# A planner of all engines' instruction orders: a model of TensorE's granted clock, two durations for each step, one lead for each step

## The diff under test

No instruction's work changes; the inputs of the planner and its model do. `work` gives two durations for each part of each step, by kind, from a table `TIMES`: how long the engine is taken, and when its result can be read. On TensorE the clock is part of the model (`Array`): it has two levels, and the level of a stretch follows from how busy TensorE was in the stretch before. A DMA can start before TensorE's last reading of its target. The lead, one number for each engine, stage and kind, becomes one for each engine, kind and step. All numbers of the lead table are new. The diff is cut to its core; `TIMES` and `LEAD` are shown by a few of their lines.

```diff
+TIMES = {
+    "pe": {
+        "band": {"xT": (0.28, 0.44), "qk": (0.71, 0.87), "v0": (1.5, 1.66), "v1": (1.41, 1.56), "score": (0.86, 0.93), "nm": (0.12, 0.27), "S0": (1.82, 1.88), "S1": (1.13, 1.2), "V": (2.24, 2.31), "den": (0.23, 0.38), "rden": (0.12, 0.27), "scale": (0.21, 0.28), "out": (3.77, 3.84), "fp4t0": (0.37, 0.52), "fp4t2": (0.4, 0.55)},
+        "causal": {"xT": (0.27, 0.42), "ffn1": (1.14, 1.21), "ffn2": (0.56, 0.74), "down": (1.41, 1.58), "qk": (1.52, 1.68), "v": (0.72, 0.89), "score0": (0.87, 0.93), "score2": (0.65, 0.72), "nm": (0.12, 0.28), "S0": (0.87, 0.93), "S1": (0.65, 0.72), "V": (0.79, 0.86), "ctx0": (0.46, 0.63), "ctx1": (0.44, 0.6), "ctxT": (0.22, 0.38), "out": (0.6, 0.71)},
...
+    "sp": {
+        "causal": {"stack": (9.1, 13.3)},
+        "chunk": {"stack": (9.1, 13.3)},
+        "lowrank": {"stack": (9.1, 13.3)},
+        "end": {"res": (1.3, 3.2)},
+    },
+}
+ORDER_OF = {"cast": ("act", "pool"), "out": ("pe", "dve", "pool"), "res": ("dve", "pool", "sp")}
+
+
+def label(eng, kind, step):
+
+    name, i = step[0], step[-1] if len(step) > 1 else 0
+    if name in ("ffn", "hid", "quant", "xq", "ctx", "S") or name == "v" and kind == "band":
+        return f"{name}{i}"
+    if name == "score" and kind == "causal":
+        return "score0" if i < 2 else "score2"
+    if name == "fp4t":
+        return "fp4t2" if i == 2 else "fp4t0"
+    if name == "V" and eng == "act" and kind == "band":
+        return "V3" if i == GROUPS - 1 else "V"
+    return name
+
+
 def work(kind, step):
 
-    name, i = step[0], step[-1] if len(step) > 1 else 0
-    big, low, fp4 = kind == "band", kind == "lowrank", AHEAD[kind] == "ffn1"
-    first = step[-1] == 0
-    narrow = name == "S" and kind in ("band", "causal") and not first
-    return {
-        "st": [("dve", 1.0), ("pool", 0.85)],
...
-    }[name]
+    found = [(eng, *TIMES[eng][kind][label(eng, kind, step)]) for eng in ENGINES
+             if label(eng, kind, step) in TIMES[eng].get(kind, {})]
+    name = step[0]
+    if name == "V" and kind != "band" and step != LAST_V[kind]:
+        return found[:1]
+    if name == "sum":
+        return sorted(found, key=lambda w: ("dve", "pool").index(w[0]))
+    order = ORDER_OF.get(name)
+    return sorted(found, key=lambda w: order.index(w[0])) if order else found
 
 
-SETTLE = {"pe": 0.18, "act": 0.12, "dve": 0.1, "pool": 0.08, "sp": 4.0}
-WAKE = {"pe": 0.05, "act": 0.03, "dve": 0.03, "pool": 0.07, "sp": 0.1}
+WAKE = {"pe": 0.145, "act": 0.05, "dve": 0.06, "pool": 0.1, "sp": 0.05}
+WRITTEN = 5.6
...
 LEAD = {
     "pe": {
-        "tail": {"band": -0.181, "causal": 0.211, "chunk": -0.624, "lowrank": 30.842},
-        "finish": {"causal": 24.547, "chunk": -0.484, "lowrank": 0.317, "end": 0.071},
...
+        "band": {
+            "den": 12.74, "rden": -39.69, "scale.0": 25.23, "scale.1": 155.11, "scale.2": 123.97, "scale.3": 107.01,
+            "out": 6.53, "xT.False": -19.05, "qk.0": -89.03, "qk.1": 97.6, "qk.2": 26.36, "qk.3": 19.24, "qk.4": 4.96,
+            "qk.5": -3.24, "qk.6": -43.78, "qk.7": -39.7, "v.0": 6.0, "v.1": 37.67, "fp4t.0": 0.12, "fp4t.1": 85.48,
+            "fp4t.2": 43.6, "score.0": -47.08, "score.1": 14.72, "score.2": -48.16, "score.3": -24.59, "score.4": -57.79,
...
-PER_UNIT = 0.0348
+PER_UNIT = 0.01873
+
+
+def lead(eng, stage, kind, step):
+
...
-            for eng, time in work(UNITS[u][0], step):
+            for eng, *time in work(UNITS[u][0], step):
...
+class Array:
+
+
+    def __init__(self):
+        self.full, self.ends, self.busy, self.last, self.tail = False, WINDOW, 0.0, 0.0, 0.0
+
+    def next_window(self):
+        share = self.busy / WINDOW
+        self.full = share >= IDLE_SHARE if self.full else share >= BUSY_SHARE
+        self.busy, self.ends = 0.0, self.ends + WINDOW
+
+    def run(self, start, time, tail):
+        while self.ends <= start:
+            upto = min(self.tail, self.ends)
+            if upto > self.last:
+                self.busy, self.last = self.busy + (upto - self.last), upto
+            self.last = max(self.last, self.ends)
+            self.next_window()
+        upto = min(self.tail, start)
+        if upto > self.last:
+            self.busy += upto - self.last
+        at, left = start, time
+        while True:
+            speed = 1.0 if self.full else 1.0 / SLOWED
+            need = left / speed
+            if at + need <= self.ends:
+                self.busy += need
+                at += need
+                break
+            self.busy += self.ends - at
+            left -= (self.ends - at) * speed
+            at = self.ends
+            self.next_window()
+        self.last, self.tail = at, at + tail * (1.0 if self.full else 1.5)
+        return at, self.tail
+
+
...
-    left = sum(len(q) for q in queues.values())
+    left, array = sum(len(q) for q in queues.values()), Array()
 
     while left:
         at = [0.0 if fill is None else done.get(released_by(*fill), UNKNOWN) for fill in held]
@@ -433,38 +579,43 @@
                 if key not in ready:
                     if any(w not in done for w in waits):
                         continue
-                    ready[key] = max((done[w] for w in waits), default=0.0) + WAKE[eng]
+                    ready[key] = max((done[w] for w in waits if (eng, w[2]) != ("sp", "pe")), default=0.0) + WAKE[eng]
                 start = max(ready[key], free[eng])
                 if eng == "pe" and step[0] in FRONT_FILLS + BACK_FILLS:
                     slot_at = narrow_at if narrow(UNITS[u][0], step) else wide_at
                     if slot_at == UNKNOWN or any(w not in done for w in opens[u, step]):
                         continue
                     start = max(start, slot_at + WAKE[eng])
-                rank = start + PER_UNIT * u - LEAD["pool" if eng == "sp" else eng][stage][UNITS[u][0]]
+                rank = start + PER_UNIT * u - lead("pool" if eng == "sp" else eng, stage, UNITS[u][0], step)
                 if best is None or rank < best[0]:
                     best = rank, start, key
             if best and (pick is None or best[1] < pick[1]):
                 pick = best
         _, start, key = pick
-        (stage, eng), (u, step, time, _) = key, queues[key][heads[key]]
+        (stage, eng), (u, step, time, waits) = key, queues[key][heads[key]]
         heads[key] += 1
         ready.pop(key, None)
         left -= 1
         if eng == "pe" and step[0] in FRONT_FILLS + BACK_FILLS:
             if narrow(UNITS[u][0], step):
-                free_now = [i for i in range(BANKS) if at[i] < UNKNOWN and at[i] + WAKE["pe"] <= start]
+                free_now = [i for i in range(BANKS) if at[i] < UNKNOWN and at[i] + WAKE["pe"] <= start + 1e-9]
                 first = max(free_now, key=lambda i: (at[i ^ 1], -i))
                 taken, sem = [first], SLOTS + first
             else:
                 first = min(range(0, BANKS, 2), key=lambda i: (max(at[i], at[i + 1]), i))
                 taken, sem = [first, first + 1], first // 2
-            waits = {held[i]: None for i in taken if held[i] is not None}
-            slots[u, step] = first, sem, counts[sem], tuple((slots[fill][1], slots[fill][2] + 1) for fill in waits)
+            fills = {held[i]: None for i in taken if held[i] is not None}
+            slots[u, step] = first, sem, counts[sem], tuple((slots[fill][1], slots[fill][2] + 1) for fill in fills)
             counts[sem] += 1
             for i in taken:
                 held[i] = u, step
-        free[eng] = start + time
-        done[u, step, eng] = start + time + SETTLE[eng]
+        if eng == "pe":
+            free[eng], done[u, step, eng] = array.run(start, time[0], time[1] - time[0])
+        else:
+            late = max((done[w] + WAKE["sp"] - (start + WRITTEN) for w in waits if (eng, w[2]) == ("sp", "pe")), default=0.0)
+            late = max(0.0, late)
+            free[eng] = start + time[0] + late
+            done[u, step, eng] = start + time[1] + late
         order[eng].append(("back" if stage in ("back", "tail") else "front", u, step))
     return order, slots, max(free.values())
```

More of the change, by code:

```diff
@@ L111, in tail_steps @@
     return [("ctx", 0), ("ctx", 1), ("ctxT",), ("out",)]
-def work(kind, step):
-    name, i = step[0], step[-1] if len(step) > 1 else 0
-    big, low, fp4 = kind == "band", kind == "lowrank", AHEAD[kind] == "ffn1"
-    first = step[-1] == 0
-    narrow = name == "S" and kind in ("band", "causal") and not first
-    return {
-        "st": [("dve", 1.0), ("pool", 0.85)],
[L122 to L157, removed]
-    }[name]
@@ new lines @@
+TIMES = {
[6 rows of a table added]
+    },
+    "act": {
[5 rows of a table added]
+    },
+    "dve": {
+        "band": {"st": (0.67, 0.75), "low": (0.33, 0.41), "sin": (0.79, 0.88), "sum": (0.98, 1.06), "score": (1.13, 1.21), "den": (1.22, 1.3), "scale": (0.59, 0.68), "out": (1.14, 1.23), "fp4q": (6.27, 6.35), "fp4t0": (0.99, 1.07), "fp4t2": (0.65, 0.73)},
```

(101 more changed lines are left out.)

## What the kernel has to compute

```python
x = x + _L0_attn_a_ref(_layernorm(x), ...)  # "band": 16 heads of 64, rope, window of 128 keys back
x = x + _L0_ffn_ref(_layernorm(x), ...)     # silu(gate) * up, int8 weights, 384 hidden
x = x + _L0_attn_b_ref(_layernorm(x), ...)  # "causal": 16 heads of 8, rope
x = x + _L0_ffn_ref(_layernorm(x), ...)
x = x + _L1_attn_a_ref(_layernorm(x), ...)  # "chunk": 16 heads of 8, rope, chunks of 64
x = x + _L1_ffn_ref(_layernorm(x), ...)     # fp4 quantisation of activations and weights, 352 hidden
x = x + _L1_attn_b_ref(_layernorm(x), ...)  # "lowrank": 16 heads, keys of rank 32
x = x + _L1_ffn_ref(_layernorm(x), ...)
```

## The kernel as it stood

| | |
|---|---|
| device time, median of 3 | 2103.52 us |
| span of the profiled execution | 2105.8 us |
| mean granted TensorE clock | 0.914 |
| VectorE busy | 1317.0 us (63%) |
| ScalarE busy | 906.8 us (43%) |
| GpSimd busy | 1134.2 us (54%) |
| chain that ended last | PE 52%, DVE 25%, POOL 7%, ACT 7%, issue 6%, DMA 2% |

### One profiled run, no edit

One profiled execution on the slowest core, in us unless ns is written; L12 is line 12 of the kernel. 1 busy time (PEld: TensorE's weight loads), 2 busy tenths in 40 slices (PEclk: granted clock), 3 DMA queues, 4 the chain that ended last, 5 costly groups with the idle time before them and its releaser, 6 DMA issues.

```text
span 2105.8 us, 51156 instructions
## 1 busy us (share of the span) xinstructions
PE 1728.7 (82%) x20493; PEld 1176.0 (56%) x20493; DVE 1317.0 (63%) x2753; ACT 906.8 (43%) x1559; POOL 1134.2 (54%) x1490
## 2 busy tenths in 40 slices
PE   3888888888888888789999998777777767778874
PEld 3455555555555555555555557766665545555553
DVE  4455666544444445465665566777877887777783
ACT  3444444444444444244444443333334534444551
POOL 5544454544444445443343345688987675555544
PEclk9899999988899999999999999989988997988896
DMA  4000000000000000133233322333333222222310
GB/s 144 1 1 1 1 2 1 1 1 2 1 1 1 1 1 1 31 86 67 62 76 69 69 61 62 78 77 85 79 84 77 61 46 53 57 58 66 66 39 8
DMA packets 167466, 88.44 MB, mean 42 GB/s; under 512 B 9394, under 2 KB 165811, under 8 KB 167235
## 3 DMA queue, kind: packets, MB, share of 16 engines
q1 hardware_dynamic: 167010, 84.65, 17.7%
q0 software_dynamic: 224, 0.54, 0.1%
HBM read 45.31 MB, written 39.85 MB: 40 GB/s over the span
## 4 chain that ended last, share of the span: by engine, by line
PE 52%; DVE 25%; POOL 7%; ACT 7%; issue 6%; DMA 2%; SPq 1%; DVEq 0%; POOLq 0%; ACTq 0%
PE slots L1398 38%; DVE nmx L1267 11%; PE ctx_ps L1398 10%; DVE sine_part L1306 4%; ACT probs L1153 3%; DVE rope_part L1317 2%; PE slots L1684 2%; DVE rope_part L1232 1%; PE slots L1464 1%; DMA band_r<-scratch 1%; ACT band_r L1064 1%; PE slots L1438 1%; DMA scratch<-parts 1%; DVE rope_part L1233 1%; ACT biased L1106 1%
## 5 line engine op out<-in xcount | busy, mean ns | idle before, releaser
L1267 DVE TENSOR_REDUCE nmx<-slots 128x8 f32<-128x1024 f32 (+2 forms) x352 | 413.8, 1218 | 204.7 <-PE slots L1398 202.1
L1153 ACT ACTIVATE probs<-slots 128x1024 f32<-128x1024 f32 (+1 forms) x416 | 359.3, 890 | 259.2 <-PE slots L1398 257.1
L1398 PE MATMUL slots<-band_r 64*64 64x64 bf16 (+4 forms) x5120 | 406.4, 271 | 57.9 <-DVE nmx L1267 26.4
L1398 PEld LDWEIGHTS slots<-band_r 64*128 64x128 bf16 (+2 forms) x5120 | 205.2, 127 | 238.5 <-issue 153.6
L1398 PE MATMUL ctx_ps<-probs,band_va 64*32 64x64 f32 (+4 forms) x5120 | 267.8, 311 | 13.1 <-ACT probs L1153 6.9
L1398 PE MATMUL slots<-mask,ident_bf 128*128 128x256 bf16 (+1 forms) x896 | 226.4, 336 | 61.1 <-DVEq L1310 26.8
L1033 POOL TENSOR_TENSOR rope_part<-biased,rope_band 128x512 f32<-128x512 f32 x128 | 163.3, 1276 | 150.6 <-ACT biased L1106 150.6
L1398 PE MATMUL slots<-nmT,pick 64*128 64x256 bf16 (+2 forms) x2560 | 218.2, 243 | 0.3 <-issue 0.3
L1398 PEld LDWEIGHTS ctx_ps<-probs,band_va 128*32 128x32 f32 (+2 forms) x5120 | 151.2, 118 | 99.6 <-issue 51.6
L1306 DVE SCALAR_TENSOR_TENSOR sine_part<-slots,bias_qk,rope_band 128x256 f32<-128x256 f32 x256 | 111.7, 478 | 127.8 <-ACT biased L1106 125.0
L1043 POOL TENSOR_TENSOR band_r<-rope_part 128x512 f32<-128x512 f32 x128 | 163.6, 1278 | 29.5 <-DVE rope_part L1317 12.6
(11 more groups left out here) (185 smaller groups left out, 3202.8 us busy)
## 6 DMA issues: line engine op xcount, KB each, us to landing
band_r<-scratch SPq DMA_DIRECT2D x192, 192.0 KB, 4.4
scratch<-parts SPq DMA_DIRECT2D x96, 192.0 KB, 2.2
scratch<-parts SPq DMA_DIRECT2D x96, 128.0 KB, 2.1
scratch<-parts SPq DMA_DIRECT2D x96, 64.0 KB, 1.8
x<-in_x SPq DMA_DIRECT2D x16, 128.0 KB, 4.8
out<-x SPq DMA_DIRECT2D x16, 128.0 KB, 1.9
band_r<-in_small SPq DMA_DIRECT2D x1, 640.0 KB, 9.0
band_r<-in_band_qk_a SPq DMA_DIRECT2D x1, 512.0 KB, 4.7
```

The costliest lines, as they stand in the source:

```text
L1153: nc.scalar.activation(probs[:, g % 2, step[2], :, 0:width], slot(u, step).rearrange("p (a n) -> p a n", a=2)[:, :, 0:width], ACT.Exp, sca ...
L1267: nc.vector.tensor_reduce(dst, src, axis=AX.X, op=ALU.max, negate=True).then_inc(free_sem(u, step), 1)
L1398: return nc.tensor.matmul(o, lhsT, rhs, start=start, stop=stop, skip_group_check=shared)
```

## Timing with the edit

Change in run time: -2.9%.

The changed kernel took 2041.8 us (median of four runs, 2040.13 to 2053.0) against 2107.56 us before: a ratio of 0.971, 95% interval 0.9676 to 0.9744. The span of the profiled execution fell from 2105.8 to 2038.2 us, by 67.6 us. Runs of one kernel differ: seven later runs of the kernel before took 2096.87 to 2114.7 us. So a stage that is a few us longer or shorter in one profile shows nothing by itself.

A forecast was written before the change was run, and what follows sets the result against it. TensorE, the longest engine, was busy for 1728.7 of 2105.8 us; better queue order would save about 45 us of idle time and about 10 us through the clock: 2103.5 - 55 = 2048 us, between 1985 and 2112 us.

The forecast's parts named there:

- An eighth of TensorE's idle time goes: Whole span: of TensorE's 377 us of idle time an eighth, about 45 us, goes through better queue order.
- The clock rises by 0.005: TensorE, whole span: some 20 us move from 1.2 to 2.4 GHz, giving back about 10 us of work.
- A little less waiting would also lift the clock: Band stage: TensorE busy 141 of 160 us at clock 0.90, so less waiting would raise the clock too.
- In the stretch from 1480 to 1640 us three engines share the limit: TensorE busy 121, VectorE 127, GpSimd 133 of 160 us; order wins only part of 39 us idle.
- The way to the other side: 64 units after the band stage: queues stand behind late heads, 32 us more, 2135 us; slower by over 0.5%: chance 0.15.
- The waits: TensorE's many short waits: 78 for row maxima (44.1 us), 27 for normalised input (29.2 us), 27 for split maxima (22.0 us).
- Waits of order, not of bandwidth: TensorE's listed waits, 44.1, 29.2 and 22.0 us, were said to come from queue order rather than bandwidth.

## Review

### Why the prediction came out right in the total, and where it missed

The main cause: in the band stage, the first sixteen units, the new leads give the four engines another order. TensorE has eight fills of PSUM with queries and keys in each of these units (the qk fills). It had made them in one block, and had stood idle between the steps of the chains that pass from engine to engine; now it makes the next unit's qk fills one or two at a time between these steps. In ten units this took 40.5 us of TensorE's idle time (62.5 to 22.0) and 33.1 us of its busy time, at a granted clock of 0.98 for 0.91 and the same 3931 matmuls. The stage ends 114.8 us earlier (883.0 to 768.2 us); the later stages give 47.2 us back. That the leads of the band units are enough for a gain of this size was shown by putting them alone into the kernel before, with its old durations and without a clock model: 2039.69 us, a ratio of 0.9693 (0.9655 to 0.9731), against 0.971 (0.9676 to 0.9744) for the whole change. It is another sum, though: there the band stage gains 78.8 us and the later stages lose 16.4 us.

**Forecast: 2048 us, faster.** Measured 2041.8 us, 6 us off. That it came so close is partly luck: the forecast is a gain of 55 us read from the whole span, and what happened is a gain of twice that in one stage and a loss in the others, which the sum has no term for.

**An eighth of TensorE's idle time goes, about 45 us.** It fell from 377.1 to 335.1 us, by 42 us. The size held as a sum of two that the prediction did not see: 65.0 us less in the band stage (883.0 - 744.2 = 138.8 us before, 768.2 - 694.4 = 73.8 us after) and 23.0 us more in the later stages.

**The clock rises by 0.005 and gives back 10 us.** In the profiled runs this term was too small. The mean clock rose by 0.010 and TensorE's busy time fell by 25.6 us, 49.8 us less in the band stage and 24.2 us more behind it. Over all runs the rise is nearer to the forecast: the median clock was 0.917 in fourteen later runs of the kernel before and 0.923 in the four of the changed one. In ten band units the clock went from 0.91 to 0.98, and busy time made up 33.1 of the 73.6 us won. "A little less waiting would also lift the clock" was the right mechanism, and nearly half of the gain there. One unit of the kernel before shows it: behind a pause of 2.31 us the granted clock was 0.70 for 5.6 us, and four score matmuls took 1.23 us; at a clock of 1.00 they took 0.70 us. The Trainium skill, in "TensorE: Matmul & The Clock Gate", "Part 1: The HAM clock gate", says that an activity monitor switches the array's clock between a half and a full rate by how busy the array has been lately. The trace agrees.

**In the stretch from 1480 to 1640 us three engines share the limit, and order can win only part of 39 us of idle time.** The step that failed is that order could only win there. The stretch belongs to the chunk stage, the third kind of attention, which lost 53.7 us (319.9 to 373.6); its clock fell from 0.89 to 0.83 and its idle time rose from 79.2 to 107.2 us. A part of this is some 260 matmuls that crossed from the causal stage ahead of it; the two stages together lost 54.4 us. With the new rules kept for the band stage and the old rules taken for all that follows, these two lost 24.3 us and the kernel took 2023.15 us, a ratio of 0.9624 (0.9587 to 0.9662), lower than that of the whole change. So the new order of the later kinds costs them about 30 us. Of the other 24 us, 10.0 stand in one longer wait for a DMA (21.6 us for 11.6); their cause stays open.

**The way to the other side: leads that fit the modelled run and not the chip, 32 us in the later units.** A loss of this kind came, and was outweighed by the band stage: 47.2 us behind the band stage, of which 23.0 us went when the later units kept the old rules. That a misfit of the model is the reason was not shown. What was shown is that the new leads of the later units depend on the durations they are planned with: the whole new table in the planner with the old durations and without the clock model took 2181.03 us (ratio 1.0379), with 534.4 us in the stage of the fourth kind (lowrank) for 436.2. With the clock taken out of the new model the kernel took 2078.55 us (0.9894), with the band stage at 771.9 us and 462.2 us in the lowrank stage for 432.1.

**The waits: 44.1 us for the row maxima, 29.2 us for the normalised input, 22.0 us for the split maxima.** The largest of the three did not move (42.1 us after); the other two fell by 14.8 and 19.2 us. The prediction passed over the second largest wait of the kernel before: 39.0 us for VectorE to give back the PSUM slots of the qk fills. It fell to 12.3 us, and in ten band units from 28.0 to 4.4 us, more than half of the idle time won there.

**Waits of order, not of bandwidth.** True in the band stage, where the order was all that changed. A rule that keeps the eight qk fills together on TensorE brought 94.2 us of idle time in ten units for 22.0, at a clock of 0.85, and 2273.03 us together; as the planner made the other engines' orders anew around the block, these are not the same waits as before the change. But spreading the fills is not enough. With the band leads on TensorE's queue alone, ScalarE, VectorE and GpSimd keeping the old ones, a band unit took 55.6 us for 51.2 before the change, 2160.4 us together. Which of the other engines' steps has to move along was not tried one by one.

### What to carry to other kernels

Where a fixed order interleaves several units, look for TensorE's short waits that recur once in each unit, and put independent matmuls of the next unit into them, with the other engines' orders planned along; judge a new order by stage, cut at the same instruction on both sides, because a total of 67.6 us can hide 114.8 us won and 47.2 us lost. Then the stages can be mixed: keeping the new order only where it wins gave another 0.9% here (0.9624 for 0.971). Priorities that come out of a fitted model can depend on its durations and on the other engines' orders: the whole table on the old durations cost 3.8%, and the band units' leads on TensorE alone lost too, but the band units' leads on all four engines won 3.1% on the old durations. So try them stage by stage.

### What the runs showed of the hardware

A pause of TensorE costs more than itself. In the kernel that keeps the eight qk fills in a block, waits of 1.09 and 2.07 us in one unit were followed by a granted clock of 0.59 (407.6 to 412.1 us) and score matmuls at 1.06 us for four. Behind further waits of up to 2.22 us the clock was 0.50 (422.2 to 428.7 us) and four of them took 1.22 us, against 0.70 us at a clock of 1.00. Over ten units that kernel had 72.1 us more idle time than the changed one, and 50.0 us more busy time at 3930 and 3931 matmuls. The Trainium skill, in "TensorE: Matmul & The Clock Gate", "HAM oscillation — how this bites in real kernels", describes how waits for DMA between bursts of matmuls make each next burst start at the half rate. The trace agrees, with a granted clock of 0.85 over the ten units, for waits that are for other engines.
